# Where three stage borders of a graph network kernel do their waiting work

**Profiler page.** How to read it: one execution, slowest core, us unless ns; L and a number is a source line. 1 busy time by engine, 2 the same in 40 slices (tenths; PEclk the granted TensorE clock), 3 DMA queues, 4 the chain that set the end, 5 groups by cost and what they waited for, 6 DMA issues and landing times. The chain is left out here.

```text
span 2384.9 us, 36372 instructions
## 1 busy us (share of the span) xinstructions
PE 1965.3 (82%) x9099; PEld 1126.0 (47%) x9100; DVE 1586.1 (67%) x3902; ACT 1295.1 (54%) x2028; POOL 757.0 (32%) x794
## 2 busy tenths in 40 slices
PE   3776779999999999499999999996935777877797
PEld 1433335545555555277777777774631222222224
DVE  6999932311212122388888888883578999999996
ACT  2489803222222222366666666662546778778786
POOL 4778710002111132366666666661000000000000
PEclk9999879999999999699999999997976999889997
DMA  5300010010000011244444444442000000000000
GB/s 176 119 1 1 1 29 2 1 6 2 5 2 1 6 12 34 57 111 108 109 108 110 108 110 109 109 106 40 1 6 0 1 1 9 9 1 10 10 2 20
DMA packets 130631, 98.55 MB, mean 41 GB/s; under 512 B 77128, under 2 KB 115736, under 8 KB 130236
## 3 DMA queue, kind: packets, MB, share of 16 engines
q0 software_dynamic: 22848, 70.61, 10.7%
q1 hardware_dynamic: 104080, 22.87, 5.3%
q10 hardware_dynamic: 3564, 3.40, 0.4%
HBM read 89.54 MB, written 20.03 MB: 46 GB/s over the span
## 5 line engine op out<-in xcount | busy, mean ns | idle before, releaser
L1005 PE MATMUL cv_py<-counts,part 125*128 125x500 fp8e4 (+1 forms) x2800 | 539.4, 354 | 0.7 <-ACT cv_W L1119 0.7
L1341 POOL DMA_INDIRECT gm_hs<-table,gm_slot x416 | 393.5, 946 | 241.6 <-DVE gm_slot L1421 138.9
L1878 PE MATMUL at_pn<-at_w,heads 125*65 125x500 f32 (+1 forms) x700 | 347.6, 606 | 106.6 <-DVE at_w L2119 106.0
L1005 PEld LDWEIGHTS cv_py<-counts,part 125*128 125x128 f16 x2800 | 258.4, 98 | 276.1 <-issue 8.8
L1370 PE MATMUL gm_pg<-gm_W,gm_hid 128*128 128x256 f32 x1664 | 378.6, 381 | 1.1 <-ACT gm_pg L1402 1.0
L1370 PEld LDWEIGHTS gm_pg<-gm_W,gm_hid 128*128 128x128 f32 x1664 | 309.3, 191 | 40.8 <-issue 2.5
L1449 DVE SCALAR_TENSOR_TENSOR aggr<-gm_pa,aggr 125x256 f32 x416 | 176.5, 424 | 102.2 <-issue 54.8
L779 PE MATMUL cs_acc<-cs_oh_k,cs_oh_s 128*125 128x500 bf16 x547 | 169.7, 430 | 74.4 <-DVE cs_oh_k L732 38.4
L2119 DVE SCALAR_TENSOR_TENSOR at_w<-at_e,counts 125x500 f32<-125x500 f32 (+1 forms) x350 | 211.0, 620 | 13.6 <-ACT at_e L1984 11.6
L1398 ACT ACTIVATE gm_pg<-gm_pg 128x1024 f32<-128x1024 f32 x104 | 104.8, 1008 | 207.3 <-PE gm_pg L1370 207.3
L2075 DVE SCALAR_TENSOR_TENSOR at_best<-at_masks,logit,at_best 125x500 f32<-125x500 f32 (+1 forms) x336 | 211.9, 675 | 0.8 <-ACT at_masks L1954 0.8
(11 more groups left out here) (307 smaller groups left out, 3014.7 us busy)
## 6 DMA issues: line engine op xcount, KB each, us to landing
gm_attr_t<-attr_t SPq DMA_DIRECT2D x416, 32.0 KB
attr_t<-in_edge_attr_t POOLq DMA_DIRECT2D x1, 12500.0 KB, 44.8
edge_all<-pairs SPq DMA_DIRECT2D x416, 1.0 KB, 1.6
gm_hs<-table,gm_slot POOLq DMA_INDIRECT x416
X<-in_x ACTq DMA_DIRECT2D x5, 625.0 KB
table<-X SPq DMA_DIRECT2D x6, 500.0 KB
out<-at_y POOLq DMA_DIRECT2D x6, 500.0 KB, 8.2
pairs<-nat SPq DMA_DIRECT2D x1, 768.0 KB
```

Source lines behind the costliest of these rows:

```text
L1005: m = nc.tensor.matmul(py[:, (L * NG + g) % 2, h, 0:k * P], part[:, i, h * 128:(h + 1) * 128], C[:, i, s0 * P:(s0 + k) * P], start=first a ...
L1341: p.indirect_dma_start(out=hs[:, q, j, :], out_offset=None, in_=dram["table"], in_offset=bass.IndirectOffsetOnAxis(ap=slot[:, q, j:j + 1], ...
L1878: nc.tensor.matmul(pn[:, n % 2, 0:k * P], H[:, i, n % 2, :], w[:, u % WB, 0:k * P], start=first, stop=last).then_inc(used, 1)
```

**Old kernel.**

| what | value |
|---|---|
| time, median of 3 | 2387.03 us |
| the profiled execution's own time | 2386.66 us |
| its span | 2384.9 us |
| TensorE busy | 1965.3 us (82%) |
| VectorE busy | 1586.1 us (67%) |
| ScalarE busy | 1295.1 us (54%) |
| GpSimd busy | 757.0 us (32%) |
| `conv_layers`, first to last instruction | 310.06 to 979.18 us |
| layer 3: last ScalarE write of `X` | starts 978.30 us, 0.60 us |
| `gated_messages`, first instruction | 983.44 us |
| its memset of `aggr` on VectorE | starts 990.29 us, 5.61 us |
| its first gather on GpSimd | starts 997.42 us |
| its first gate on ScalarE, then first message on VectorE | start 1004.08 and 1005.12 us |

**Computes.**

```python
x = _layernorm(x + _L0_gnn_ref(x, W, b, edge_index))      # mean of the neighbours of x @ W.T + b
x = _layernorm(x + _L1_gnn_ref(x, ...))                   # three times: gather-sum, @ W[i], + b, norm, gamma, beta, relu
x = _layernorm(x + _L2_gnn_ref(x, ..., edge_attr_64, ...))# messages: sigmoid(silu(attr @ W1 + b1) @ W2 + b2) * h[src]
x = _layernorm(x + _L3_gnn_ref(x, ...))                   # attention over the neighbours
```

**Change tried.** It has three parts. In layer 0 the four transposes of the weights move from before the first sums to after step 23 of the 25 steps of the first group, into the other PSUM half; ScalarE's copy of them stays first in its order. In every layer `take` of the last group (6) is issued before `finish` of group 5, and in layer 3 gamma and beta of groups 5 and 6 are applied by VectorE in place of GpSimd. In `gated_messages` the six weight loads are issued by ScalarE in place of SyncE, and VectorE computes the lanes and the first two sets of gather slots before it clears `aggr`, without waiting for the weights.

```diff
@@ conv_layers, TensorE
-                    if L == 0:
+                    def turn_first():
+                        pe.wait_ge(tl["done"], 1)
                         pe.wait_ge(eyed, 2)
                         pe.wait_ge(S["w_in"], 32)
                         for i in range(2):
                             for o in range(2):
-                                last = nc.tensor.transpose(py[:, i, o, 0:128], wt[:, o, i * 128:(i + 1) * 128], eye[:])
+                                last = nc.tensor.transpose(py[:, 1, i, o * 128:(o + 1) * 128], wt[:, o, i * 128:(i + 1) * 128],
+                                                           eye[:])
                         last.then_inc(turned, 1)
-                        pe.wait_ge(S["y_out"], 1)
...
                         if L == 0 and g == 1:
                             pe.wait_ge(tl["done"], 1)
+                            pe.wait_ge(S["y_out"], 1)
...
+                            if L == 0 and g == 0 and i == NB - 2:
+                                turn_first()
@@ conv_layers, GpSimd
+                        if last_layer and g >= NG - 2:
+                            self_loops(g)
+                            continue
@@ conv_layers, ScalarE
-                        a.copy(W[:].rearrange("p i (o q) -> p i o q", o=2), py[:, :, :, 0:128]).then_inc(S["y_out"], 1)
+                        a.copy(W[:], py[:, 1, :, 0:D]).then_inc(S["y_out"], 1)
...
                     take(0)
                     for g in range(NG):
+                        if g == NG - 2:
+                            take(g + 1)
                         finish(g)
-                        if g + 1 < NG:
+                        if g + 1 < NG - 1:
                             take(g + 1)
@@ conv_layers, VectorE
-                                v.wait_ge(S["affine"], g + 1)
+                                if g < NG - 2:
+                                    v.wait_ge(S["affine"], g + 1)
+                                else:
+                                    v.wait_ge(S["centred"], g + 1)
+                                    for name, op in (("gamma", ALU.mult), ("beta", ALU.add)):
+                                        link(v.tensor_tensor(tmp[:, 0:k, :], tmp[:, 0:k, :],
+                                                             rows[name][:, L - 1:L, :].broadcast_to((P, k, D)), op))
@@ gated_messages: these six loads leave SyncE's block and head ScalarE's
+                for i in range(2):
+                    a.dma_start(W1[i * AT:(i + 1) * AT, :], dram["L2_gnn_W1"]).then_inc(loaded, 16)
+                a.dma_start(W2[:], dram["L2_gnn_W2"].rearrange("(h p) o -> p h o", p=128)).then_inc(loaded, 16)
+                a.dma_start(b2[:, 0, :], dram["L2_gnn_b2"].partition_broadcast(ET)).then_inc(loaded, 16)
+                with nc.allow_non_contiguous_dma(reason="256 numbers, once"):
+                    a.dma_start(b1[:, 0:1], dram["L2_gnn_b1"][0:128].rearrange("(p a) -> p a", a=1)).then_inc(loaded, 16)
+                    a.dma_start(b1[:, 1:2], dram["L2_gnn_b1"][128:256].rearrange("(p a) -> p a", a=1)).then_inc(loaded, 16)
@@ gated_messages, VectorE
                 v.wait_ge(const, NCONST)
-                v.wait_ge(loaded, 16 * NLOAD)
-
-                v.memset(aggr[:], 0.0).then_inc(cleared, 1)
                 v.tensor_tensor(lane[:], edge[:, :, 1], tab["first"][:], ALU.subtract).then_inc(lanes, 1)
                 v.wait_ge(lanes, 1)
...
+                def later_slots(g, q, h):
+                    if not isinstance(g, int) or g >= 2:
+                        turn_slots(g, q, h)
...
+                for g in range(2):
+                    turn_slots(g, g, 0)
+                v.memset(aggr[:], 0.0).then_inc(cleared, 1)
                 v.wait_ge(cleared, 1)
-                skewed(v, NEG, [(0, message), (2, turn_slots), (-1, add), (0, lower), (0, onehots)])
+                skewed(v, NEG, [(0, message), (2, later_slots), (-1, add), (0, lower), (0, onehots)])
```

More of the change, by code:

```diff
@@ L1311, in _ @@
             def _(sp):
[L1312 to L1318, removed]
                 def load(g, q, h):
```

**Estimate beforehand.** TensorE was taken to bound the four layers, so removing its idle time at their borders shortens the run. Gains of 5.5 + 18 + 4.5 + 1.4 = 29.4 us, a little lost to a new wait, gave 2358.5 us, range 2353 to 2366.

**Effect.** Faster: a run takes 1.3% less time than it did.

The changed kernel took 2353.97 us (median of 4 runs, 2351.4 to 2356.55), the kernel before 2385.54 us (4 runs, 2383.92 to 2387.75): ratio 0.9867, 95% interval 0.985 to 0.9884, or 31.6 us less. Timed a second time beside the experiments it took 2351.49 us against 2381.0 us, ratio 0.9876 (0.9856 to 0.9897). The forecast was 2358.5 us, range 2353 to 2366, from a sum of 29.4 us. The kernel before took some 4.5 us less the second time, so the 2351.49 us lie under the range although the gain, 29.5 us, is close to the forecast one.

What follows compares the result with a forecast made beforehand.

Steps and rivals of the forecast that it cites:

- The borders of layers: Between layers: take of group 6 issued first removes 12.85 us of TensorE waits and about 5.5 us of slow clock; gain 18.
- The start of layer 0: Layer 0: first sums start about 6.7 us earlier, less 1.2 us; gain 5.5 us.
- the 1.2 us: Layer 0: taken off because the transposes stay in TensorE's order and the sums now warm up the clock themselves.
- The end of layer 3: Layer 3: take and project and half of GpSimd's passes leave the path, finish of group 5 starts 1.2 us later; gain 4.5 us.
- the named term: End of layer 3: half of GpSimd's two passes of 2.34 us goes, as VectorE does them in about 1.2 us each.
- The step that VectorE finishes the groups in order: End of layer 3: project of group 6 no longer waits 13.74 us, but VectorE still takes the groups in order.
- The messages: Start of the messages: attributes are issued at once, but the product at 991.67 then waits for the weights; gain 1.4 us.
- the weights are complete near 990.3 as now: Start of the messages: the weights' arrival does not move, and the product at 991.67 waits for it.
- the gathers, over 10 us earlier, change nothing: Messages: the gathers come 10 us earlier but were not awaited; no gain is counted for them.
- The likely loss: Whole kernel: a little of the 29.4 us gain is expected to be lost to a small new wait.
- the forecast's way to a slower time: Within the layers: TensorE without pauses is granted a lower clock, costing over 29 us, say 2395 us; chance of slower 0.02.

**Why the prediction held, and where a term was off.**

The main cause of the 31.6 us is that ScalarE takes the small last group's sums before it finishes the group ahead of it, so that TensorE no longer stands idle between layers and its next products no longer run at the low clock. With this order of take put alone into the kernel before, the kernel took 2362.21 us against 2380.8 (ratio 0.9929, 0.9913 to 0.9946; by it 16.9 us less), and in its trace the stretch over three borders of layers fell from 479.84 to 460.98 us, as in the full change (460.99).

**The borders of layers** were forecast at 18 us: 12.85 us of waits (2.26, 5.20 and 5.39) and about 5.5 us more of products at a low clock behind them. The trace gives 18.85 us: project of group 6 (its product with the weights, which waited for the take) comes 2.42, 5.37 and 5.54 us sooner after its layer's first project, and what lies from there to the next layer's first project falls from 23.73, 24.03 and 23.61 us to 21.95 each, another 5.5 us. That the second part is the clock is shown by a kernel that leaves every wait in place and has TensorE do spare products in them: the granted share behind the first border was 1.00, which is 2.4 GHz, in place of 0.57 over four us, and the same three stretches took 5.2 us less. Timed, that kernel gained only 5.0 us (2.6 to 7.4) with spare products at the start of layer 0 counted in, so in the mean execution the low clock may cost less than in these traces. The Trainium skill, page "TensorE: Matmul & The Clock Gate", section "What's actually happening", says that the throttled clock is the default and that activity releases it; the trace agrees, as spare work alone kept the clock up.

**The start of layer 0** was forecast at 5.5 us: 6.7 us of earlier start, less 1.2 us for the transposes among the sums and for a longer warming up. The first trace showed 7.6 us, and with the transposes alone moved the kernel took 2373.07 us against 2380.8 (7.6 us less, 5.2 to 9.8). The mis-sized term is the 1.2 us. The transposes took 0.60 us, and the move left no longer warming up to pay for. The warming up is not a fixed price of the order of work: the clock rose 6.1 us after the first sums before and 3.0 us after them in the changed kernel, but the changed kernel a second time needed 6.0 us, and a kernel with the old start needed 3.1 us. Compared like with like the gain is 38.10 - 31.85 = 6.25 us (late rise) or 36.43 - 30.49 = 5.94 us (early rise), which is the 6.7 us less the 0.60 us. So about 6.1 us belong to the change, and some 1.5 us of the first trace's 7.6 to when the clock happened to rise. The same page and section of the Trainium skill say that the transition varies by half a us from run to run, with where the first product falls. Here it moved by 3 us between two executions of the same code, and the measurement decides; the traces show that it moves and not why.

**The end of layer 3** was forecast at 4.5 us and gave 4.90, from 29.95 to 25.05 us between project of group 5 and the last write of X. The size came out partly by luck, since the terms named for it (2.7 us of take and project, half of two passes of 2.34 us, less a start 1.2 us later) add up to 3.8 us. The order of take alone gave 1.51 us (28.44 us), as 2.7 - 1.2 says. Gamma and beta on VectorE gave the other 3.4 us, where the named term was 2.3: each pass over four blocks took 1.23 us there against 2.34 on GpSimd, and the two passes of the last, single block took 0.42 us each against 0.72. The Trainium skill, page "GPSIMD Engine Reference", section "Engine selection", puts elementwise work with two inputs at about half VectorE's speed on GpSimd; here the ratio is 1.9. What was not in the forecast is that VectorE's next operation also fell, from 1.41 to 1.22 us (0.61 to 0.42 us in the single block), once GpSimd's subtraction of the self loops no longer ran beside it. In all eight traces it took 1.41 or 1.42 us with that subtraction beside it and 1.22 or 1.23 us without, and GpSimd's four subtractions took 2.47 us beside it against 1.49 us alone: each of the two engines slowed the other. The step that VectorE finishes the groups in order was right too: the order of take alone brought TensorE's wait there from 13.74 to 0.60 us, and only 1.51 us of time went.

**The messages** were forecast at 1.4 us and gave 2.1: the first product came 6.31 us after the stage's first instruction instead of 8.22. The step "the weights are complete near 990.3 as now" was off by 0.5 to 0.8 us: issued from ScalarE's queue at the same moment, they let the first product start at 6.0 to 6.3 us, not 6.9. From the last write of X to the first gate (ScalarE's first operation on the gates) the three traces with the new stage took 22.67 to 23.68 us and the five with the old one 24.78 to 25.78. Most of the spread within each is when the clock rises: from the first product to the first gate it took 11.4 us where the clock rose 8.4 us after that product and 12.4 us where it rose 10.5 us after it. That the gathers, over 10 us earlier, change nothing was right: with the messages changed alone, the way from the first gate to the last addition stayed at 629.9 us (630.7 before). By its time alone that kernel was not told apart from the one before (ratio 0.9992, 0.9981 to 1.0002).

**The likely loss** of about one us to a new wait did not come: TensorE waits for no low part (the second of a node's two fp16 parts) in the new order. Nor did the forecast's way to a slower time: without its pauses TensorE kept the full clock, with 1.00 granted over the 427 us from 500 to 927 us of the changed kernel.

The terms came out at about 6.1 + 18.85 + 4.90 + 2.1 = 32 us against 29.4 forecast; each was on the side of too little, and the time lies near the lower end of the range. Timed a second time, the change gained 29.5 us (2351.49 against 2381.0 us), so the forecast gain was met both times, the time itself to within 1.5 us of the range.

**What to carry to other kernels.**

Where an in-order engine both releases the next stage and tidies up the last one, issue the short release first: here four changed lines gave over half of the whole gain (16.9 of 31.6 us). Price a wait of TensorE at the border of stages at more than its own length, since the products behind it may run at half clock; here 13.3 us of waits cost 5.5 us more. Idle time counted ahead of an engine is not the time that goes with it: at the last border the order of take alone removed 13.1 us of TensorE's idle time and 1.51 us of the run, because VectorE's order of groups set the end.

**What the runs showed that was not expected.**

The granted clock rises at different places in executions of the same code, 3.0 or 6.0 us after the first product at the start of layer 0, which moves that stretch by 1.4 us (30.49 and 31.85 us). The clock fell after a wait of 2.26 us in the kernel before and did not after one of 2.25 us in the kernel with the transposes alone moved, worth 1.7 us. An equal busy time says little by itself: over the whole run TensorE's stayed the same, while it fell by 8.9 us in the layers and rose by 9.0 us in a part that no change touched. Two traces of such kernels should be compared stretch by stretch, and only between stretches in which the clock did the same.
